# Matmuls of ones, whose results nobody reads, between the tile transposes of a two-FFN, one-attention kernel's first unit

**Profiler page.** How to read it: one execution, slowest core, us unless ns; L and a number is a source line. 1 busy time by engine, 2 the same in 40 slices (tenths; PEclk the granted TensorE clock), 3 DMA queues, 4 the chain that set the end, 5 groups by cost and what they waited for, 6 DMA issues and landing times.

```text
span 2995.9 us, 65786 instructions; the slowest of 8 cores (2989.0 to 2995.9 us)
## 1 busy us (share of the span) xinstructions
PE 2937.8 (98%) x24592; PEld 1647.6 (55%) x24874; DVE 1078.4 (36%) x1923; ACT 1403.0 (47%) x1549; POOL 316.7 (11%) x559
## 2 busy tenths in 40 slices
PE   7999999999999999999999999999999999999999
PEld 3458448544464464554654446446455465747556
DVE  4443122554433424424355443342442431313321
ACT  2110110223777777777722377777777772010110
POOL 2112001100011010110110001101011010101000
PEclk9999999999999999999999999999999999999999
DMA  7886658666364364463666736436446355646554
GB/s 249 281 296 219 151 166 241 190 184 207 112 189 154 128 180 149 149 210 102 191 199 199 208 112 188 155 127 172 158 148 203 111 175 188 225 161 222 180 182 163
DMA packets 227874, 541.19 MB, mean 181 GB/s; under 512 B 81200, under 2 KB 130608, under 8 KB 216304
## 3 DMA queue, kind: packets, MB, share of 16 engines
q1 hardware_dynamic: 205888, 461.72, 49.6%
q0 software_dynamic: 21680, 75.25, 7.2%
HBM read 443.56 MB, written 83.89 MB: 176 GB/s over the span
## 4 chain that ended last, share of the span: by engine, by line
PE 91%; DVE 3%; issue 2%; DMA 2%; ACT 2%; SPq 0%; DVEq 0%; ACTq 0%; POOL 0%; POOLq 0%
PE psS L581 21%; PE psF L581 20%; PE psF L620 11%; PE psV L620 11%; PE psV L1353 9%; PE psS L1336 9%; PE psS L1072 7%; PE psV L1087 2%; PE psS L1087 1%; ACT eb L1374 1%; DVE hsb L680 1%; DVE thb L672 0%; DMA bvb<-L_attn_bv 0%; DMA wint<-L_ffn_w_up 0%; PE psF L465 0%
## 5 line engine op out<-in xcount | busy, mean ns | idle before, releaser
L1374 ACT ACTIVATE eb<-psS,cb 128x1024 bf16<-128x1024 f32 x1024 | 1083.5, 1110 | 350.0 <-PE psS L1336 350.0
L1353 PEld LDWEIGHTS psV<-Vs,eb 128*128 128x128 bf16 x8192 | 341.4, 97 | 268.3 <-issue 188.0
L652 ACT ACTIVATE thb<-psS 128x512 f32<-128x512 f32 x192 | 114.6, 597 | 769.4 <-PE psS L581 764.7
L1353 PE MATMUL psV<-Vs,eb 128*128 128x65 bf16 x8192 | 410.0, 194 | 0.0
L581 PE MATMUL psF<-xnf,wus 128*128 128x512 bf16 x1466 | 394.8, 380 | 9.6 <-DVE hsb L680 5.8
L620 PE MATMUL psF<-wds,hsb 128*128 128x256 bf16 x3072 | 393.2, 273 | 0.0
L581 PE MATMUL psF<-xnf,wgs 128*128 128x512 bf16 x1430 | 386.3, 379 | 6.1
L581 PE MATMUL psS<-xnf,wgs 128*128 128x512 bf16 x1503 | 363.1, 382 | 5.9 <-ACT xnf L479 3.0
L581 PE MATMUL psS<-xnf,wus 128*128 128x512 bf16 x1505 | 361.3, 380 | 3.2 <-DVE hsb L680 1.6
L620 PE MATMUL psV<-wds,hsb 128*128 128x256 bf16 x3048 | 337.0, 273 | 0.0
L620 PEld LDWEIGHTS psV<-wds,hsb 128*128 128x128 bf16 x3048 | 297.3, 98 | 35.5
(11 more groups left out here) (104 smaller groups left out, 1789.6 us busy)
## 6 DMA issues: line engine op xcount, KB each, us to landing
wgs<-wgT SPq DMA_DIRECT2D x156, 512.0 KB, 3.7
wus<-wuT SPq DMA_DIRECT2D x156, 512.0 KB, 4.9
wds<-wdT SPq DMA_DIRECT2D x52, 1536.0 KB, 8.9
xb<-L_attn_x SPq DMA_DIRECT2D x32, 512.0 KB, 6.3
rb<-L_attn_x SPq DMA_DIRECT2D x64, 256.0 KB, 5.9
x1s<-rb POOLq DMA_DIRECT2D x64, 256.0 KB, 5.3
xb<-x1s SPq DMA_DIRECT2D x32, 512.0 KB, 6.3
wgs<-w SPq DMA_DIRECT2D x32, 512.0 KB, 6.4
```

The costliest lines, as they stand in the source:

```text
L652: e.activation(th, gate_bank(u, j), AF.Silu, scale=QS).then_inc(s_gc, 1)
L1353: inst = e.matmul(bank(psV, par)[:, qt * 65:(qt + 1) * 65], eb[:, (i % NE) * 1024 + par * 512 + qt * 128: (i % NE) * 1024 + par * 512 + (q ...
L1374: e.activation(eb[:, (i % NE) * 1024:(i % NE + 1) * 1024], psS[:, (i % 2) * 1024:(i % 2 + 1) * 1024], AF.Exp, bias=cb8[:, hp:hp + 1], scal ...
```

**Starting point.**

| What | Value |
|---|---|
| median time | 2996.56 us |
| lowest time | 2996.42 us |
| the profiled execution's own time | 2997.47 us |
| its span | 2995.9 us |
| spans of the 8 cores | 2989.0 to 2995.9 us |
| TensorE busy | 2937.8 us, 98% of the span |
| VectorE, ScalarE busy | 36%, 47% |
| share of the chain that ended last | TensorE 91%, VectorE 3%, issue 2%, DMA 2%, ScalarE 2% |

**Task.**

```python
x = x + 0.5 * ffn(layernorm(x), w_gate, w_up, w_down)     # hidden 3072
x = x + attn(layernorm(x) * ln_g + ln_b, Wq, bq, Wk, bk, Wv, bv)   # 16 heads of 64
x = x + 0.5 * ffn(layernorm(x), w_gate, w_up, w_down)

def ffn(x, wg, wu, wd):                 # weights scaled by 1/127
    h = silu(x @ wg.T) * (x @ wu.T)
    return h @ wd.T
```

**Change tried.** In the first unit TensorE gets further matmuls. Each multiplies a 128x128 block of ones with 512 columns of ones (a part of the tile `gsb`, not yet in use, read as bf16, set to one by VectorE as its first instruction) and writes a PSUM bank that holds nothing at that time. 28 stand ahead of the transposes of tile 0; 9, 4, 2 and 4 follow those of tiles 0, 1, 2 and 3; 4 follow each of tiles 5 and 6; and 5 follow tile 7, behind a wait that tile 4 has been evacuated. No other instruction is changed.

```diff
+    s_fill = sem("s_fill")
...
+    ones = gsb[:, 0:256].bitcast(BF16)
+
+    def fill(e, n, out):
+        for _ in range(n):
+            e.matmul(out, ones[:, 0:128], ones, start=True, stop=True)
...
             if what == "pro":
+                if k == 6 and i == 0:
+                    e.wait_ge(s_fill, 1)
+                    fill(e, 28, bank(psS, 3))
                 if k == 6 and 1 <= i <= 4:
                     transposes(e, u.t0 + i - 1)
+                    fill(e, (9, 4, 2, 4)[i - 1], bank(psS, 3))
...
                 if u.from_int and i == 3 and k == 15:
                     for l in range(4, 8):
                         transposes(e, u.t0 + l)
+                        if l in (5, 6):
+                            fill(e, 4, bank(psV, 1))
+
+                    e.wait_ge(s_ev, 5)
+                    fill(e, 5, bank(psF, 0))
...
             if what == "pro":
+                if k == 0 and i == 0:
+                    e.memset(ones, 1.0).then_inc(s_fill, 1)
                 if k == 0 and i < 4:
                     ln_stats(e, u.t0 + i)
```

**Estimate beforehand.** The prediction took TensorE to bound the kernel (98% busy, 91% of the chain of waits). Gains of 0.6 us at the first slow stretch and 2.5 us at the second summed to 3.1 us, giving 2993.4 us, range 2991.0 to 2996.0 us.

**Effect.** The edit cost 0.86% of the run time.

The changed kernel takes 3025.17 us against 2997.22 us before (medians of five executions each; the 2996.56 us of the table above are of the first three of before). The ratio is 1.0086, with a 95% interval of 1.0071 to 1.0101, so the kernel is 0.9% slower.

A forecast was written before the change was run, and what follows sets the result against it.

The forecast's parts named there:

- The step that failed: TensorE, first unit: it bounds the kernel, so time its own work gives back near the start should last to the end.
- 0.6 + 2.5 us: First unit: 0.6 us from the product at 28.75 no longer waiting for TensorE, 2.5 us from the second slow stretch.
- The way named for a slower kernel: Clock stays low under the new matmuls, all 28 cost 0.42 us, first gate matmul about 7 us late: 3004 us.
- Both starts at full speed: Gate matmuls from 19.82 and passes from 41.81 us: new matmuls keep TensorE busy, so passes take 1.73 us.
- The size of the gain: Whole kernel: 3.1 us shorter, 0.6 us from the first slow stretch and 2.5 us from the second.
- move along: Weight loads after the second stretch are released by the work itself and come earlier too, so 2.5 us count in full.
- The first gain: Slow gate matmuls from 19.82 us: 1.6 us won, 0.6 us reaching the end, the rest a longer wait for tiles 4 to 7.

**Why the prediction was wrong.**

**The main cause of the measured outcome.** The kernel is 28 us slower because in most executions two or four cores of a die (once a pair on each die) lose clock soon after the start: granted 0.81 from about 47 to 207 us, 160 us at a price of 30 us, while the other cores end within a few us of before. Undoing either half of the change undoes it: with the new matmuls up to the first gate pass alone it was seen in none of 8 executions (ratio 1.0009), with those around the second set of transposes alone in none of 8 (0.9997), with both in 11 of 14 (4 of 4 where the new matmuls multiply zeros, 7 of 10 with ones). With both kept and only the dense restart at 41 us thinned, every second matmul of its first 6.9 us multiplying ones, it was seen in none of 11 (1.0009), on a chip where a thinned first gate pass left it in 3 of 8. So what the fall took, as far as these runs go, was the restart of the gate and up matmuls at full clock and undiluted at 41 us, and ahead of it a first stretch begun at full clock too. Together they do not always bring it: 3 of those 14 executions had none, and in the profiled one the other die, restarting within 0.6 us, kept its clock.

**The step that failed** is the one that took time given back near the start to last to the end. The prediction's sum holds what the slow passes cost, 0.6 + 2.5 us, and no term for clock lost later on, in answer to the denser work. In its place the runs showed 160 us at 0.81, a loss of 30 us on two or four cores of a die. The prediction reckoned with a slow and a full clock, and those two levels are all that the trace of before shows in this stretch. How a whole die takes to a denser start could not be read from it, and the range, 2991.0 to 2996.0 us, left no room for it.

**The way named for a slower kernel** was another: a clock that stays low under the new matmuls, for 3004 us. It did not happen. The 28 at the head take 8.7 us, where at 0.42 us each they would take 11.8 us, and the first gate pass starts at 18.9 us on the core that is now slowest.

**Both starts at full speed: right.** The first two passes, gate and up, take 1.73 us each from start to start instead of 3.36 us and 1.84 us, and the two after the transposes of tile 7 also 1.73 us instead of 2.99 and 2.97 us.

**The size of the gain: too large, even where the clock held.** Forecast were 3.1 us, 0.6 us from the first stretch and 2.5 us from the second. Over all cores with a mean clock of 0.997 or more, on one chip, the changed kernel was 0.6 us shorter (2992.9 +- 0.4 against 2993.5 +- 0.2 us, means with standard errors), and with the matmuls around the second set of transposes alone 1.4 us (2992.1 +- 0.4). The eleventh up pass waits for a product that VectorE makes only behind the conversion of newly loaded int32 weights. On core 4 it starts at 64.92 instead of 68.55 us, 3.6 us earlier, and the core ends 3.7 us earlier; core 7 was 3.8 us earlier there (64.64 against 68.41 us) and ended 2.0 us later (2996.2 against 2994.2). The waits of TensorE on core 7 after (us in total, times, longest us), those for loads:

```profile
PE psS L1107 <- DMA wds<-w: 3.3, 2, 2.6
...
PE psS L594 <- DMA wus<-wuT: 0.9, 1, 0.9
...
PE psF L594 <- DMA wus<-wuT: 0.7, 1, 0.7
```

Together they are 4.9 us; the same view of this core of the kernel before has no wait of TensorE that a load ended. So in this execution TensorE arrives earlier and some loads do not come earlier with it, against the prediction's clause that they "move along". That this is where the gain went is not shown: core 7 of the kernel before ended anywhere between 2988.7 and 2997.0 us from one execution to the next on one chip, and no run isolated the loads.

**The first gain does turn into a wait: right, and worse.** Of the first 1.6 us the prediction let 0.6 us reach the end and the rest turn into a longer wait for tiles 4 to 7. With the new matmuls up to the first gate pass alone the kernel was no faster, and its undisturbed cores 1.7 us longer than before (2995.2 against 2993.5 us): on core 7 TensorE finished early, waited 2.34 us for tile 6 instead of 1.31 us, and its clock fell before the last two sets of transposes (1.01 us instead of 0.61 us for eight).

**What stays open** is how the new matmuls ahead of the first gate pass act. Thinning that pass alone left the loss of clock in 3 of 8 executions. What that kernel shares with the changed one is the full clock from about 9 us on; a rule that joins this with the restart was not tested. Nor do the runs show why one die falls and the other does not, why it is sometimes a pair of cores and sometimes a die, or what ends it at 207 us.

The Trainium skill, "TensorE: Matmul & The Clock Gate", in the warning on a peak-current limiter in Part 1, describes a third level of 13/16 for a whole die once three of its cores run dense matmuls, within 5 to 20 us. The level agrees (0.81), and so does the delay if it is counted from the restart (6 to 8 us), but not from the first gate pass at 18.9 us (29 us). The Trainium skill has the limit hold while the load lasts; here it ended at 207 us, with 14 us of the same dense matmuls still to come, and later stretches of dense matmuls on all cores ran at 1.00. The Trainium skill names the whole die; here it was only a pair of a die's cores in 8 of 14 executions with the loss (those of the thinned first gate pass counted in). The Trainium skill also says that operands of all ones or all zeros do not trip it; the thinned restart, half of whose matmuls multiply ones, is in line with that and does not test it. That this limiter is what acts here is not shown.

**What to carry to other kernels.**

Keeping TensorE's clock up with idle matmuls gains at most the slow passes that it removes, here some 4 us of 2997, and it can cost far more, here 28 us, if the clock answers to the dense work that then sets in at full speed; look at the granted clock of every core, not of one, and at several executions. Where such matmuls are worth a try, put them at one wait at a time: at either wait alone the loss to 0.81 was seen in none of 8 executions. A restart thinned with matmuls of ones kept the clock too, but it gave back more than the full clock had won. None of these kernels was faster than the one of before beyond the noise (ratios 0.9997 to 1.0009). And a core that finishes early ahead of a wait has gained nothing; its clock may fall in the longer wait.

**What the runs showed of the hardware.**

The granted clock has a level of 0.81 beside 0.5 and 1.00, at which a pass of eight 128x512 matmuls takes 2.10 us from start to start instead of 1.73 us. In the two traces that show it, it set in 6 to 8 us after the restart, on the four cores of one die within 1 us of each other, and lasted about 160 us: 47.4 to 207 us on core 3 of the changed kernel, 48 to 207 us on a core of the one with zeros. It ended with the load unchanged. Matmuls of zeros and of ones carry TensorE's clock from half to full as others do: in the changed kernel 28 of ones take 8.70 us, with zeros 8.51 us, and the transposes behind either take 0.61 us for eight, against 1.01 us before. The column of the granted clock is not to be taken alone near the start. In the kernel of before it says 1.00 from 20 to 22 us, where the gate matmuls come 0.42 us apart, as they do from 42 to 44 us, where it says 0.50:

```profile
20.00:22.00 2.00, 2.00 (x6) 0.69 (x5) 0.00 (x0) 0.00 (x0) 0.00 (x0) 1.00 0.93 320
42.00:44.00 2.00, 2.00 (x6) 0.64 (x5) 0.00 (x0) 0.00 (x0) 0.00 (x0) 0.50 1.01 399
```
